# Latent scores of two heads next to each other, and next weights by pieces of 512 columns in six buffers

## The diff under test

In the latent stage a unit of the loop is no longer one head with two row tiles but one row tile of two heads: the two score products next to each other read the two halves of the partitions. The probabilities of a pair are kept in buffers for both heads, the product with the values starts when both tiles of a pair are turned, one round later, and the output one round later. In the experts stage the ring for the next weights has six buffers of 512 columns (before: two of 1024; 24 pieces become 32).

```diff
-                def score(h):
-                    pe.wait_ge(proj_copied, h // 2 * 2 + 2)
-                    half = slice(h % 2 * R, (h % 2 + 1) * R)
-                    for t in range(OT):
-                        wait(pe, probs_ready, upto(h - 1, OT, t + 1))
-                        nc.tensor.matmul(psum[:, SCORES + t, :], q_cur[half, h // 2 % 2, t * P:(t + 1) * P],
-                                         k_cur[half, h // 2 % 2, :], start=True, stop=True).then_inc(s_mm, 1)
-
-                def turn(h):
-
-                    pe.wait_ge(norm_ready, h + 1)
-                    for m in range(NT):
-                        if m == 0:
-                            wait(pe, copied_a, h)
-                        if m == 2:
-                            wait(pe, copied_v, h)
-                        for t in range(OT):
-                            at = m % 2 * OWN + t * P
-                            last = nc.tensor.transpose(psum[:, TURNED + m // 2, at:at + P],
-                                                       probs[:, h % 2, t, m * P:(m + 1) * P], ident[:])
-                        if m % 2:
-                            last.then_inc(turned, 1)
+                def score(u):
+
+
+                    p, tile = u // 2, u % 2
+                    pe.wait_ge(proj_copied, 2 * p + 2)
+                    wait(pe, probs_ready, upto(u - 1, 2))
+                    for hh in range(2):
+                        half = slice(hh * R, (hh + 1) * R)
+                        nc.tensor.matmul(psum[:, SCORES + hh, :], q_cur[half, p % 2, tile * P:(tile + 1) * P],
+                                         k_cur[half, p % 2, :], start=True, stop=True).then_inc(s_mm, 1)
+
+                def turn(u):
+
+                    pe.wait_ge(norm_ready, u + 1)
+                    for hh in range(2):
+                        wait(pe, (copied_a, copied_v)[hh], u)
+                        for m in range(NT):
+                            last = nc.tensor.transpose(psum[:, TURNED + hh, m * P:(m + 1) * P],
+                                                       probs[:, u % 2, hh, m * P:(m + 1) * P], ident[:])
+                        last.then_inc(turned, 1)
 
                 def multiply(h):
-                    pe.wait_ge(copied_v, h + 1)
-                    pe.wait_ge(copied_a, h + 1)
+                    pe.wait_ge((copied_a, copied_v)[h % 2], h // 2 * 2 + 2)
                     wait(pe, lat_copied, h)
                     for m in range(NT):
-                        last = nc.tensor.matmul(psum[:, PV, 0:OWN], v_cur[:, m, :], probs_t[:, h % 2, m, :],
+                        last = nc.tensor.matmul(psum[:, PV, 0:OWN], v_cur[:, m, :], probs_t[:, h // 2 % 2, h % 2, m, :],
                                                 start=(m == 0), stop=(m == NT - 1))
                     last.then_inc(pv_mm, 1)
...
                        ((score, 1), (project_q, 3), (project_k, 2), (turn, 0)),
-                       ((multiply, -1), (put_out, -2)))
+                       ((multiply, -2), (put_out, -3)))
...
-                def exponentials(h):
-                    wait(act, turned, upto(h - 2, 2))
-                    wait(act, rden_ready, upto(h - 2))
-                    for t in range(OT):
-                        act.wait_ge(max_ready, upto(h, OT, t + 1))
-                        nc.scalar.activation(probs[:, h % 2, t, :], psum[:, SCORES + t, :], ACT.Exp,
-                                             bias=nmx[:, h % 2, t:t + 1],
-                                             accum_out=den[:, h % 2, t:t + 1]).then_inc(probs_ready, 1)
+                def exponentials(u):
+                    wait(act, turned, upto(u - 2, 2))
+                    wait(act, rden_ready, upto(u - 2))
+                    for hh in range(2):
+                        act.wait_ge(max_ready, upto(u, 2, hh + 1))
+                        nc.scalar.activation(probs[:, u % 2, hh, :], psum[:, SCORES + hh, :], ACT.Exp,
+                                             bias=nmx[:, u % 2, hh:hh + 1],
+                                             accum_out=den[:, u % 2, hh:hh + 1]).then_inc(probs_ready, 1)
...
-                def copy(h):
-                    wait(act, pv_mm, upto(h - 2))
-                    act.wait_ge(turned, upto(h, 2, 1))
-                    nc.scalar.activation(probs_t[:, h % 2, 0:2, :].rearrange("p m n -> p (m n)"), psum[:, TURNED, :],
+                def copy(u):
+                    p, tile = u // 2, u % 2
+                    wait(act, pv_mm, upto(2 * p - 4))
+                    act.wait_ge(turned, upto(u, 2, 1))
+                    nc.scalar.activation(probs_t[:, p % 2, 0, :, tile * P:(tile + 1) * P],
+                                         psum[:, TURNED, :].rearrange("p (m n) -> p m n", m=NT),
                                          ACT.Copy).then_inc(copied_a, 1)
...
-    RING = 2
-
-    def __init__(self, nc, st, tag, turns, widest, *weights):
-        self.nc, self.turns = nc, turns
+    def __init__(self, nc, st, tag, turns, widest, ring, *weights):
+        self.nc, self.turns, self.RING = nc, turns, ring
         widest = min(widest, max(high.shape[2] for _, high, _ in weights))
         whole = st.sbuf(f"{tag}_whole", [P, self.RING, widest])
         self.loaded = [st.sem(f"{tag}_loaded{k}") for k in range(self.RING)]
...
-                                  lambda st, turns: SplitWork(nc, st, "s1", turns, 1024, (io["W0g"], *w_in), (io["W1g"], *w_out)),
+                                  lambda st, turns: SplitWork(nc, st, "s1", turns, 512, 6, (io["W0g"], *w_in), (io["W1g"], *w_out)),
```

More of the change, by code:

```diff
@@ L1463, in latent_stage @@
         k_cur = st.sbuf("lat_k_cur", [P, 2, N])
[L1464 to L1468, removed]
+        probs = st.sbuf("lat_probs", [P, 2, 2, N])
+        probs_t = st.sbuf("lat_probs_t", [P, 2, 2, NT, OWN])
+        nmx = st.sbuf("lat_nmx", [P, 2, 2])
+        den = st.sbuf("lat_den", [P, 2, 2])
+        rden = st.sbuf("lat_rden", [P, 2, 2])
         v_cur = st.sbuf("lat_v_cur", [P, NT, C])
@@ L1541, in project_q @@
                     wait(pe, proj_copied, h)
-                    wait(pe, x_ready, (h - 5) // GROUP * OT)
+                    wait(pe, x_ready, (h - 6) // GROUP * OT)
                     for c in range(DC):
@@ L1551, in project_k @@
                     wait(pe, proj_copied, h + 1)
-                    wait(pe, x_ready, (h - 4) // GROUP * OT)
+                    wait(pe, x_ready, (h - 5) // GROUP * OT)
                     nc.tensor.matmul(psum[:, SHARED, :], w_kr[:, h * R:(h + 2) * R], rows_t[:],
                                      start=True, stop=True).then_inc(proj_mm, 1)
-                def score(h):
-                    pe.wait_ge(proj_copied, h // 2 * 2 + 2)
-                    half = slice(h % 2 * R, (h % 2 + 1) * R)
-                    for t in range(OT):
-                        wait(pe, probs_ready, upto(h - 1, OT, t + 1))
-                        nc.tensor.matmul(psum[:, SCORES + t, :], q_cur[half, h // 2 % 2, t * P:(t + 1) * P],
-                                         k_cur[half, h // 2 % 2, :], start=True, stop=True).then_inc(s_mm, 1)
@@ L1592, in put_out @@
                     pe.wait_ge(lat_copied, h + 1)
-                    pe.wait_ge(proj_copied, min((h + 5) // 2 + 1, H // 2) + min((h + 4) // 2 + 1, H // 2))
+                    pe.wait_ge(proj_copied, min((h + 6) // 2 + 1, H // 2) + min((h + 5) // 2 + 1, H // 2))
                     for t in range(OT):
@@ L1648, in _ @@
                         (copy, 0)),
-                       ((exponentials, 1), (copy_lat, -1)))
+                       ((exponentials, 1), (copy_lat, -2)))
                 search.rest(search.act_slot, act)
@@ L1664, in _ @@
                 nc.vector.tensor_tensor(v_cur[:, :, hi], rows[:, :, hi], rot[:, :, hi], ALU.add).then_inc(v_ready, 1)
[L1666 to L1670, removed]
-                                                AX.X, ALU.max, negate=True).then_inc(max_ready, 1)
@@ L1673, in normalise @@
[L1673 to L1680, removed]
-                    last.then_inc(norm_ready, 1)
@@ L1683, in copy, with maxima @@
[L1683 to L1687, removed]
+                def maxima(u):
+                    wait(dve, probs_ready, upto(u - 2, 2))
+                    for hh in range(2):
+                        dve.wait_ge(s_mm, upto(u, 2, hh + 1))
+                        nc.vector.tensor_reduce(nmx[:, u % 2, hh:hh + 1], psum[:, SCORES + hh, :],
+                                                AX.X, ALU.max, negate=True).then_inc(max_ready, 1)
@@ new lines, in normalise @@
+                def normalise(u):
+                    wait(dve, norm_ready, upto(u - 2))
+                    dve.wait_ge(probs_ready, upto(u, 2))
+                    nc.vector.reciprocal(rden[:, u % 2, :], den[:, u % 2, :]).then_inc(rden_ready, 1)
+                    dve.wait_ge(rden_ready, upto(u))
+                    for hh in range(2):
```

(14 more changed lines are left out.)

## What the kernel has to compute

```python
# latent attention: 16 heads, 64 rotary columns each, kv of 128 columns
(B, S, L) = (2, 256, 256)
DIM_Q, H, K, D_C, D_CQ, R = (512, 16, 128, 128, 384, 64)
...
# experts: 8 experts of 192 columns, the best two of each row
g = jnp.einsum('th,eih->eti', x, gate_w)
u = jnp.einsum('th,eih->eti', x, up_w)
h = jax.nn.silu(g) * u
y = jnp.einsum('eti,ehi->eth', h, down_w)
out = jnp.einsum('eth,te->th', y, coeff)
...
# the layer after them, whose weights W0 and W1 the experts stage prepares
D = jnp.dot(X.astype(jnp.float32), W0.T) + bias0
D = jax.nn.gelu(D, approximate=False).astype(jnp.float16)
E = jnp.dot(D.astype(jnp.float32), W1.T) + bias1
```

## The kernel as it stood

| What | Value |
| --- | --- |
| Median of three runs | 1326.73 us |
| The profiled execution, its time | 1326.93 us |
| Its span (slowest of 8 cores, core 0) | 1325.1 us |
| Spans of the cores | 1301.9 to 1325.1 us |
| Busy: TensorE, VectorE, ScalarE, GpSimd | 942.3, 917.2, 666.7, 399.6 us |
| Mean granted clock of core 0 | 0.826 |

### Its profile

The page is one execution under the profiler, slowest core; times in us unless marked ns, Lnnn a source line. Parts: engine busy times, 40 slices in busy tenths (PEclk is TensorE's granted clock), DMA queues, the critical chain, the costliest instruction groups (busy, mean ns, idle before and its releaser), DMA issues. The chain is left out here.

```text
span 1325.1 us, 15662 instructions; the slowest of 8 cores (1301.9 to 1325.1 us)
## 1 busy us (share of the span) xinstructions
PE 942.3 (71%) x5216; PEld 458.0 (35%) x5224; DVE 917.2 (69%) x1512; ACT 666.7 (50%) x1244; POOL 399.6 (30%) x369
## 2 busy tenths in 40 slices
PE   3688769784455577774988678898745868656757
PEld 1233334331122122221532234454424633244335
DVE  4557772767687599989797668788858867553450
ACT  2667543653465366654687454533655318632411
POOL 2511120220544144535552432200000039724400
PEclk9667677878678788887999779999878888977869
DMA  7100000000631111115910100010220014323200
GB/s 213 49 0 0 24 8 0 26 7 25 223 127 56 40 32 33 32 33 172 294 51 9 55 17 1 1 64 31 97 82 0 1 56 146 94 68 109 82 9 16
DMA packets 25953, 79.14 MB, mean 60 GB/s; under 512 B 4465, under 2 KB 6130, under 8 KB 21906
## 3 DMA queue, kind: packets, MB, share of 16 engines
q1 hardware_dynamic: 19458, 67.38, 15.9%
q10 hardware_dynamic: 6416, 10.76, 3.0%
HBM read 69.20 MB, written 0.52 MB: 53 GB/s over the span
## 5 line engine op out<-in xcount | busy, mean ns | idle before, releaser
L288 POOL TENSOR_SCALAR ss_below<-ss_unit 128x1024 uint8<-128x1024 f32 x256 | 287.6, 1124 | 513.0 <-PE psum L314 435.1
L311 PE MATMUL psum<-ss_stack,ss_minus 128*64 128x512 f16 x1024 | 244.9, 436 | 145.2 <-ACT ss_error L358 114.9
L394 DVE TENSOR_REDUCE ss_errors<-ss_error 128x16 f32<-128x1024 f32 x256 | 298.9, 1211 | 39.6 <-ACT ss_error L358 35.1
L358 ACT ACTIVATE ss_error<-psum 128x512 f32<-128x512 f32 x512 | 272.9, 609 | 79.4 <-PE psum L314 48.1
L314 PE MATMUL psum<-ss_below,ss_add 128*64 128x512 fp8e4 x1024 | 242.2, 429 | 0.0
L311 PEld LDWEIGHTS psum<-ss_stack,ss_minus 128*64 128x64 f16 x1024 | 71.2, 117 | 313.4 <-issue 241.5
L314 PEld LDWEIGHTS psum<-ss_below,ss_add 128*64 128x64 bf16 x1024 | 75.0, 121 | 30.3 <-issue 18.3
L2219 POOL CAST gq_ident<-ident 128x128 f16<-128x128 f32 x1 | 0.3, 291 | 229.5 <-POOLq L64 229.5
L769 PE MATMUL psum<-gat_probs_t,gat_feat 128*64 128x512 f32 (+1 forms) x128 | 59.1, 619 | 12.7 <-ACT gat_sum_t L853 12.7
L925 DVE COPY gat_probs_t<-psum 128x512 f32<-128x512 f32 (+1 forms) x32 | 17.7, 553 | 55.6 <-PE psum L757 55.6
L1768 DVE MAX8 th_top<-th_work 128x8 f32<-128x512 f32 x80 | 54.8, 685 | 0.1
(11 more groups left out here) (441 smaller groups left out, 1924.4 us busy)
## 6 DMA issues: line engine op xcount, KB each, us to landing
ss_w<-in_w_quantised SPq DMA_DIRECT2D x16, 512.0 KB, 4.0
ss_stack<-ss_halves ACTq DMA_DIRECT2D x64, 128.0 KB, 2.6
bf_whole<-in_d_w SPq DMA_DIRECT2D x4, 1024.0 KB, 7.4
le_store<-in_d_w SPq DMA_DIRECT2D x4, 1024.0 KB
lw_wq<-in_Wq SPq DMA_DIRECT2D x4, 1024.0 KB, 8.3
out_weights<-in_Wo SPq DMA_DIRECT2D x4, 1024.0 KB, 6.5
ss_w<-in_w_quantised SPq DMA_DIRECT2D x4, 1024.0 KB, 5.1
ss_unit<-in_w_quantised SPq DMA_DIRECT2D x4, 1024.0 KB, 5.6
```

Of the source, the lines that this page charges most:

```text
L288: self.nc.gpsimd.tensor_scalar(self.below[:, n % self.RING, :], self.unit[:, g % self.UNITS, :], -1.0 / (FIRST + s), QMAX, ALU.mult, ALU.a ...
L311: nc.tensor.matmul(acc[half(row), :], self.minus[:], self.stack[:, g % self.UNITS, row, at], start=True, stop=False)
L358: self.nc.scalar.activation(self.error[:, n % self.ERRORS, k * 512:(k + 1) * 512], self.psum[:, self.bank_of[2 * n + k], :], ACT.Square, b ...
L394: nc.vector.tensor_reduce(self.errors[:, g % 2, :, s], self.blocks(self.error[:, n % self.ERRORS, :]), AX.X, ALU.add).then_inc(self.summed, 1)
```

## Timing with the edit

The edit saved 3.3% of the run time.

The kernel took 1281.45 us (median of four runs, 1279.98 to 1305.08) against 1326.33 us before in the same comparison: a ratio of 0.9671, 95% interval 0.9639 to 0.9703, some 44 us.

What follows compares the result with a forecast made beforehand. It took ScalarE's 34.6 us of standing for transfers to hold the experts stage, and TensorE, with VectorE close behind, the latent stage. Sum: 1326.7 - 17 (experts) - 4 (latent) = 1306 us, range 1293 to 1320.

Steps and rivals of the forecast that it cites:

- the experts stage, 17 us forecast: Experts stage, about 1162 to 1272 us: of 27.3 us in which TensorE stands for two products, about 17 come back.
- each chunk keeps its own chain from engine to engine: Experts stage: the reason given for counting only about 17 of TensorE's 27.3 us of standing as won back.
- TensorE's busy time: Experts stage, 1181 to 1272 us: TensorE given as busy 60.5 of 91 us, with no change of it counted.
- six let five transfers run ahead: Experts stage, weight ring: six buffers let five transfers run ahead; the finer casts move the same bytes.
- The latent stage at 4 us: Latent stage, about 733 to 972 us: overlapping score products hide one instruction in four, some 7 us, counted as 4.
- The forecast's reservation: Latent stage: VectorE close behind, units waiting for both exponentials and multiplication a step later cut some 7 us to 4.
- The drain: End of the latent loop: it grows by a round, counted in the other case within a latent loss of 8 us.
- The rival: Experts stage stays tied to VectorE's low parts, gaining 3 us; latent loop loses 8: 1332 us; slower given 0.06.

## Looking back

### Why the prediction was wrong in size

**The cause.** The kernel became faster by some 44 us, mainly because ScalarE no longer stands for transfers in the middle of its queue. With two buffers it did so for 34.6 us, with six for 0.2, and the experts stage fell from 105.9 to 73.3 us; with the ring alone changed the kernel took 1288.95 us, about 31 us below the kernel before (23 to 39 by its 95% interval). With two buffers of 512 columns in the kernel after, the standing came back (44.9 us) and so did the stage's time (111.8 us), so it is the depth and not the smaller pieces.

**The term that was mis-sized: the experts stage, 17 us forecast and 32.6 measured.** The forecast found the right wait, ScalarE's 34.6 us for transfers, and then counted from another: the 27.3 us in which TensorE stood for two products (15.9 for the low parts, 11.4 for the coefficients), of which it took 17. Its reason for taking only a part was that each chunk keeps its own chain from engine to engine. That step failed. In the loop the work of a chunk is spread over several rounds, which can hide its chain, while ScalarE passes all chunks in order; and across five rings the stage followed ScalarE's standing, 44.9, 34.6, 20.4, 12.5 and 0.2 us going with stages of 111.8, 105.9, 96.5, 88.1 and 73.3 us. The sum should have taken off most of the 34.6 us.

**A term that was missing: TensorE's busy time.** The forecast gave it as 60.5 us in the 91 us from the first cast on and counted no change of it; it fell to 47.6 at the full granted clock, with 8.4 us of idle time left. Had the 60.5 us been a floor, the stage could not have lost more than its 30.5 us of idle time; on these two cores it lost 35.4 (107.85 to 72.45 us). The clock alone did not bring it, though: with twenty products a round that nothing reads added to the kernel before, the granted clock rose from 0.75 to 0.93 and the stage took 110.7 us, no less. With six buffers ScalarE waits 25.9 us for TensorE, so there the full clock is part of how short the stage could get; how large a part stays open. The Trainium skill, "TensorE: Matmul & The Clock Gate", section "What's actually happening", says that the clock goes to half when TensorE has been idle and to full when it has been busy; the rows agree, 0.76 with 30.5 us of idle time in 91 and 1.00 with 8.4 in 56.

**Two buffers were too few, and the forecast did not ask how many are needed.** The forecast said only that six let five transfers run ahead. A buffer is away for its transfer, the cast on ScalarE and the subtraction on GpSimd: 2.8 + 0.63 + 1.15 = 4.6 us with three buffers of 512. The loop takes a piece each 1.31 us when nothing stands, so three buffers (one piece each 1.53 us) are too few and four would be the least by this estimate. It is a lower bound: it gives a loss of some 7 us for three buffers, and with three ScalarE stood 20.4 us. Four were not run. The Trainium skill, "Trainium Kernel Development and Optimization", section "Best Practices", advises double buffering to overlap transfers with work; here two buffers left 34.6 us of standing and six left 0.2.

**The latent stage at 4 us.** It gave 6.8 us up to its last addition and 3.7 in its drain by the medians of eight cores, 5 and 3 by the means over all profiled cores. The forecast let only one in four score instructions be hidden, the second of one head behind the first of the other, some 7 us. The trace shows two in four hidden: four instructions in 1.13 us in place of 1.98, and 19.6 us for all 64 in place of 34.6. So the overlap took 15.0 us off TensorE's busy time on these products, of which 5 to 7 reached the stretch. The forecast's reservation, that VectorE is close behind and each unit now waits for both exponentials, fits that, though no run prices it. With the projection put between the two products the stretch lost 14.9 us and was 8.1 us longer than before the change, but there the projection also delays the second product. The Trainium skill, "TensorE: Matmul & The Clock Gate", section "The mechanism" of its part on packing small matmuls, says that products in different row groups of the array run at the same time; the 1.13 us agree for 64 rows and fp32.

**The drain.** The forecast counted a longer drain as a cost, as multiplication and output come a round later. It became a gain: the order in VectorE's queue shifted so that one rounding step in place of two stands behind the last addition, and the next stage starts 7.66 in place of 11.59 us after it, in every core profiled.

**The rival.** The forecast's other case was a stage that stays tied to VectorE's low parts and a latent loop that loses 8 us. The first did not appear: that wait of TensorE fell from 15.9 to 2.8 us. The latent loop became shorter, not longer, as long as the scores overlap.

### What to carry to other kernels

When an engine that works in order mixes background work with steps that others wait for, each wait of the background work holds up all of them: price it at the standing of that engine, not at the idle time seen further down. Size a ring by the round trip of one buffer (transfer, and every engine that must be done with it) divided by the time in which one piece is taken, and take that as the least number: with three buffers ScalarE stood 20.4 us here where this sum gave some 7. The size of the pieces came second here. And when idle time of TensorE goes, its busy time is not a floor: look at the granted clock of the stretch.

### What the runs showed of the hardware that was not expected

- Two fp32 products of 64 rows each, in the two halves of the partitions, overlap in full: their four instructions of 512 columns took 1.13 us, as long as two did with the products apart (1.12), and 1.98 us when the four were two row tiles of one head, in the same half.
- VectorE's subtraction of 256 columns took 0.41 to 0.43 us where no subtraction of GpSimd ran at the same time. Where one did it took, with one exception in the kernel after (0.43), 0.74 us or more: up to 2.14 us in the kernel before, where GpSimd's pieces last up to 2.14 us, and up to 1.24 us in the kernel after, where most last 1.16. With two buffers of 512 columns it was at most 1.17 us and the stage still took 111.8, so this was not what held it.
- A transfer of 256 KB took 2.6 us from issue to landing with two such buffers, 2.8 with three and 3.0 to 3.3 with six (medians; two kernels have six): keeping more of them under way lengthened each by 15 to 27 per cent and still more than halved the time between pieces (70 to 27 us for all by the estimate above).
